# Ids spread by a product, norm scaling on two engines, and the attention norm's inverse root as one power

### Which function is being tuned?

```python
x = embed[tokens] + _PE[None, :, :]
for i in range(L):                      # L = 2
    h = _ln(x, ln1_s[i], ln1_b[i])
    h = _scan_attn(h, ...)              # q, k, v; causal convolution of k and v; gated scan
    x = x + h
    h = _ln(x, ln2_s[i], ln2_b[i])
    x = x + jax.nn.gelu(h @ ff1_k[i] + ff1_b[i]) @ ff2_k[i] + ff2_b[i]
h = _ln(x, lnf_s, lnf_b) @ out_k + out_b
...
# inside _scan_attn
o = jnp.einsum('bhsd,bhsde->bhse', q, attn)
nrm = jnp.linalg.norm(o, axis=3, keepdims=True)
o = o / jnp.maximum(nrm, EPS)
...
h = h + attention(layernorm(h));  h = h + ffn(layernorm(h))
```

### What was edited?

1. The token ids come as one row of 4 KB, are cast on VectorE, and spread to all partitions by a product with a row of ones. The one-hot comparison reads that product in PSUM. The partition numbers come from an iota on GpSimd. The table is loaded in two parts, the embedding first, and the identity comes in one DMA with the columns.
2. In each layer norm of the tower VectorE scales two of the four tiles and ScalarE the other two, with a shift that VectorE computes first.
3. The attention norm's inverse root is a power on GpSimd (step norm_pow, tiles of 128x32), and a copy on VectorE spreads it; before, it was a seed with three Newton steps on VectorE.
4. ORDER and KEEP_BUSY are new lists throughout: 52 of the constant products in place of 86, and of zeros in place of ones. The steps of the attention norm and of the start stand in other places.

```diff
     def sync_setup(sp):
-        load_ids(sp, 0)
+        sp.dma_start(ids[:], a["token_ids"].unsqueeze(0)).then_inc(ids_in, 16)
+        sp.dma_start(columns[:], a["columns"]).then_inc(columns_in, 16)
         sp.dma_start(raw_kvq[:], a["raw_kvq"]).then_inc(raw_in, 16)
-        load_ids(sp, 1)
         sp.dma_start(taps[:].rearrange("p h t -> p (h t)"), a["taps"]).then_inc(taps_in, 16)
...
     def scalar_setup(act):
-        act.dma_start(table[:], a["table"]).then_inc(table_in, 16)
-        act.dma_start(columns[:], a["columns"]).then_inc(columns_in, 16)
-        act.dma_start(ident[:], a["ident"]).then_inc(table_in, 16)
+        act.dma_start(embed[:].rearrange("p v d -> p (v d)"), a["embed"]).then_inc(embed_in, 16)
+        act.dma_start(pos[:].rearrange("p c d -> p (c d)"), a["pos"]).then_inc(pos_in, 16)
         act.dma_start(masks[:], a["masks"]).then_inc(masks_in, 16)
...
+        if step == "ids":
+            dve.wait_ge(ids_in, 16)
+            dve.tensor_copy(ids_row[s][:], ids[:, s, :]).then_inc(prep, 1)
+        elif step == "hot":
...
             for v in range(VC):
-                dve.tensor_scalar(hot[s][:, v, :], ids[s][:], number[:, v:v + 1], None, ALU.is_equal)\
-                    .then_inc(begun, 1)
+                dve.tensor_scalar(hot[s][:, v, :], bank("ids", s)[:], number[:, v:v + 1], None, ALU.is_equal)\
+                    .then_inc(prep, 1)
...
+        if step == "spread":
+            pe.wait_ge(prep, prep_at["ids", s])
+            pe.matmul(claim(pe, "ids", s)[:], one_row[:], ids_row[s][:], start=True, stop=True).then_inc(pe_begun, 1)
...
         elif step == "xn":
             dve.wait_ge(ln_rstd[s], l + 1)
-            for j in range(J):
+            dve.scalar_tensor_tensor(out=shift[s][:], in0=mv[s][:, J // 2:J, 0], scalar=-1.0,
+                                     in1=rstd[s][:, J // 2:J], op0=ALU.mult, op1=ALU.mult).then_inc(xn_made[s], 1)
+            for j in range(J // 2):
                 ins = dve.tensor_scalar(xn[s][:, j, :], x[s][:, j, :], mv[s][:, j, 0:1], rstd[s][:, j:j + 1],
                                         ALU.subtract, ALU.mult)
...
+        elif step == "xn":
+            act.wait_ge(xn_made[s], 2 * l + 1)
+            for j in range(J // 2, J):
+                ins = act.activation(xn[s][:, j, :], x[s][:, j, :], ACT.Identity,
+                                     bias=shift[s][:, j - J // 2:j - J // 2 + 1], scale=rstd[s][:, j:j + 1])
+            ins.then_inc(ln_act[s], 1)
...
         elif step == "chain":
             dve.tensor_tensor(m2[s][:], bank("sum", s, l)[:, 0:J * HEADS], floor[s][:], ALU.max)\
-                .then_inc(g, 1)
-            dve.wait_ge(g, k + 1)
-            dve.tensor_scalar(mh[s][:], m2[s][:], -0.5, None, ALU.mult).then_inc(g, 1)
-            dve.tensor_scalar(y[s][:].bitcast(I32), m2[s][:].bitcast(I32), -0.5, RSQRT_SEED,
-                              ALU.mult, ALU.add).then_inc(g, 1)
-            for n in range(3):
-                dve.wait_ge(g, k + 3 + 3 * n)
-                dve.tensor_tensor(yy[s][:], y[s][:], y[s][:], ALU.mult).then_inc(g, 1)
-                dve.wait_ge(g, k + 4 + 3 * n)
-                dve.tensor_tensor(yy[s][:], yy[s][:], mh[s][:], ALU.mult).then_inc(g, 1)
-                dve.wait_ge(g, k + 5 + 3 * n)
-                if n < 2:
-                    dve.scalar_tensor_tensor(out=y[s][:], in0=yy[s][:], scalar=1.5, in1=y[s][:],
-                                             op0=ALU.add, op1=ALU.mult).then_inc(g, 1)
-                else:
...
+                .then_inc(norm_step[s], 1)
+        elif step == "norm_spread":
+            dve.wait_ge(norm_rstd[s], l + 1)
+            dve.tensor_copy(sq[s][:], y[s][:].unsqueeze(2).to_broadcast([P, J * HEADS, HD])).then_inc(norm_step[s], 1)
...
+        elif step == "norm_pow":
+            pool.wait_ge(norm_step[s], 2 * l + 1)
+            pool.tensor_tensor(y[s][:], m2[s][:], minus_half[:], ALU.pow).then_inc(norm_rstd[s], 1)
...
-                pe.matmul(bank(*name)[:, 0:P], ones[:], ones[:], start=True, stop=True)
+                pe.matmul(bank(*name)[:, 0:P], zeros[:], zeros[:], start=True, stop=True)
```

The first steps of ORDER, before and after:

```diff
-    ("hot", 0, 0, 0), ("q_bias", 0, 0, 0, 7), ("q_high", 0, 0, 0), ("q_add", 0, 0, 0), ("q_low", 0, 0, 0),
-    ("hot", 1, 0, 0), ("look", 0, 0, 0, 4), ("look", 1, 0, 0, 3), ("kv_bias", 0, 0, 0, 2), ("embed", 0, 0, 0),
-    ("stats", 0, 0, 0), ("kv_high", 0, 0, 0), ("embed", 1, 0, 0), ("pow", 0, 0, 0), ("kv_add", 0, 0, 0),
...
+    ("ids", 0, 0, 0), ("spread", 0, 0, 0, 0), ("ids", 1, 0, 0), ("spread", 1, 0, 0, 1), ("hot", 0, 0, 0),
+    ("look", 0, 0, 0, 2), ("hot", 1, 0, 0), ("embed", 0, 0, 0), ("stats", 0, 0, 0), ("look", 1, 0, 0, 3),
+    ("embed", 1, 0, 0), ("kv_high", 0, 0, 0), ("kv_low", 0, 0, 0), ("pow", 0, 0, 0), ("xn", 0, 0, 0),
...
```

More of the change, by code:

```diff
@@ L50 @@
 GK_SLOTS, ATT_SLOTS = 2, 2
-START_UP = ("hot", "look", "kv_high", "kv_low", "kv_bias", "kv_add", "q_high", "q_low", "q_bias", "q_add", "q_parts",
+START_UP = ("ids", "spread", "hot", "look", "kv_high", "kv_low", "kv_bias", "kv_add", "q_high", "q_low", "q_bias", "q_add", "q_parts",
             "gate_spread", "f1_high", "f1_low", "f1_bias", "f1_add", "head_high", "head_low", "head_bias", "head_add")
@@ L56 @@
          "conv_out", "turn_v", "vT_out", "gate", "gate_mul", "gated", "state", "state_low", "floor", "qk", "mask",
-         "av", "apply", "norm", "sum", "chain", "unit", "unit_out", "wo", "wo_out", "f1", "gelu", "f2", "f2_out",
+         "av", "apply", "norm", "sum", "chain", "norm_pow", "norm_spread", "unit", "unit_out", "wo", "wo_out", "f1", "gelu", "f2", "f2_out",
          "head", "head_out")
 ORDER = [
-    ("hot", 0, 0, 0), ("q_bias", 0, 0, 0, 7), ("q_high", 0, 0, 0), ("q_add", 0, 0, 0), ("q_low", 0, 0, 0),
@@ L71 @@
[L71 to L80, removed]
@@ L96 @@
[L96 to L105, removed]
@@ L106 @@
[L106 to L110, removed]
@@ new lines @@
+    ("bias", 0, 0, 0), ("floor", 0, 0, 0), ("mask", 1, 0, 0), ("qk", 1, 0, 1, 5, 7, 3, 6), ("norm", 0, 0, 0),
+    ("sum", 0, 0, 0, 2), ("state", 1, 0, 0, 0), ("chain", 0, 0, 0), ("norm_pow", 0, 0, 0), ("av", 1, 0, 0, 1),
+    ("mask", 1, 0, 1), ("f1_bias", 0, 0, 0, 4), ("norm_spread", 0, 0, 0), ("unit", 0, 0, 0, 2), ("av", 1, 0, 1),
+    ("unit_out", 0, 0, 0), ("wo", 0, 0, 0, 5), ("state_low", 1, 0, 0), ("av", 1, 0, 2), ("av", 1, 0, 3),
+    ("apply", 1, 0, 0), ("wo_out", 0, 0, 0), ("stats", 0, 1, 0), ("norm", 1, 0, 0), ("sum", 1, 0, 0, 7),
@@ new lines @@
+    ("floor", 1, 0, 0), ("chain", 1, 0, 0), ("pow", 0, 1, 0), ("xn", 0, 1, 0), ("turn", 0, 1, 0, 3),
+    ("norm_pow", 1, 0, 0), ("norm_spread", 1, 0, 0), ("unit", 1, 0, 0, 6), ("high", 0, 1, 0), ("low", 0, 1, 0),
+    ("unit_out", 1, 0, 0), ("f1", 0, 0, 0, 2), ("bias", 0, 1, 0), ("w_high", 0, 1, 0), ("w_high", 0, 2, 0),
+    ("f1_add", 0, 0, 0), ("wo", 1, 0, 0, 5), ("f1", 0, 0, 1, 1), ("gelu", 0, 0, 0), ("gelu", 0, 0, 1),
+    ("w_low", 0, 0, 0), ("f1", 0, 0, 2, 0), ("f2", 0, 0, 0, 7), ("f2", 0, 0, 1), ("wo_out", 1, 0, 0),
@@ new lines @@
+    ("av", 0, 1, 0, 1), ("av", 0, 1, 1), ("av", 0, 1, 2), ("q_out", 1, 1, 0), ("qk", 1, 1, 0, 4, 3, 5, 0),
+    ("av", 0, 1, 3), ("head_high", 0, 0, 0), ("floor", 0, 1, 0), ("apply", 0, 1, 0), ("norm", 0, 1, 0),
+    ("w_high", 0, 3, 0), ("state", 1, 1, 0, 6), ("sum", 0, 1, 0, 7), ("mask", 1, 1, 0), ("state_low", 1, 1, 0),
+    ("chain", 0, 1, 0), ("qk", 1, 1, 1, 2, 4, 3, 5), ("norm_pow", 0, 1, 0), ("norm_spread", 0, 1, 0),
+    ("unit", 0, 1, 0, 1), ("unit_out", 0, 1, 0), ("wo", 0, 1, 0, 0), ("mask", 1, 1, 1), ("av", 1, 1, 0, 7),
@@ new lines @@
+    ("floor", 1, 1, 0), ("av", 1, 1, 1), ("av", 1, 1, 2), ("av", 1, 1, 3), ("apply", 1, 1, 0), ("wo_out", 0, 1, 0),
+    ("stats", 0, 3, 0), ("norm", 1, 1, 0), ("sum", 1, 1, 0, 6), ("pow", 0, 3, 0), ("xn", 0, 3, 0),
+    ("chain", 1, 1, 0), ("norm_pow", 1, 1, 0), ("norm_spread", 1, 1, 0), ("turn", 0, 3, 0, 1), ("unit", 1, 1, 0, 2),
+    ("high", 0, 3, 0), ("low", 0, 3, 0), ("f1", 0, 1, 0, 4), ("w_low", 0, 2, 0), ("unit_out", 1, 1, 0),
+    ("f1", 0, 1, 1, 3), ("wo", 1, 1, 0, 5), ("f1", 0, 1, 2, 0), ("gelu", 0, 1, 0), ("gelu", 0, 1, 1),
@@ new lines @@
+    ("r_high", 1, 1, 0), ("m", 1, 0, 1), ("r_low", 1, 1, 0), ("r_high", 1, 1, 1), ("m", 1, 1, 0, 6),
+    ("r_low", 1, 1, 1), ("b_up", 0, 1, 0, 1), ("b_up", 0, 2, 0, 4), ("m", 1, 1, 1), ("silu", 0, 1, 0),
+    ("b_low", 1, 0, 1), ("hid", 0, 1, 0), ("m_high", 1, 0, 0), ("m_low", 1, 0, 0), ("hid_high", 0, 0, 0),
+    ("m_high", 1, 1, 0), ("b_gate", 0, 2, 0, 2), ("silu", 0, 2, 0), ("m_low", 1, 1, 0), ("b_up", 0, 3, 0, 7),
+    ("attn", 1, 0, 0, 0), ("attn", 1, 1, 0, 3), ("hid_high", 0, 1, 0), ("b_gate", 0, 3, 0, 1),
@@ new lines @@
+    ("silu", 1, 2, 0), ("b_up", 1, 2, 0, 3), ("hid_low", 1, 0, 0), ("hid", 1, 1, 0), ("hid_high", 1, 1, 0),
+    ("hid_low", 1, 1, 0), ("down", 1, 0, 0, 0, 4), ("hid", 1, 2, 0), ("silu", 1, 3, 0), ("b_up", 1, 3, 0, 1),
+    ("b_up", 1, 4, 0, 5), ("hid", 1, 3, 0), ("down", 1, 1, 0), ("silu", 1, 4, 0), ("add", 0, 0, 0),
```

(130 more changed lines are left out.)

236 lines of the change are left out of this document (110 added, 126 removed).

### What does the profiler show before the change?

How to read it: one execution, slowest core, us unless ns; L and a number is a source line. 1 busy time by engine, 2 the same in 40 slices (tenths; PEclk the granted TensorE clock), 3 DMA queues, 4 the chain that set the end, 5 groups by cost and what they waited for, 6 DMA issues and landing times.

```text
span 266.5 us, 5585 instructions; the slowest of 8 cores (264.3 to 266.5 us)
## 1 busy us (share of the span) xinstructions
PE 243.8 (91%) x2274; PEld 212.0 (80%) x2274; DVE 160.0 (60%) x419; ACT 85.4 (32%) x160; POOL 55.3 (21%) x47
## 2 busy tenths in 40 slices
PE   8399899987999999789888999999999999999992
PEld 8398798776888878678877888898987889989881
DVE  0169369998556689886876557543278332483421
ACT  0302317220731641415033322503234523145250
POOL 3013000004230620021306921010010003053361
PEclk9869999999999999999999999999999999999998
DMA  7999910000000030000000000000000000000112
GB/s 105 318 324 341 334 74 2 0 2 0 2 2 2 10 150 2 0 2 1 0 2 0 0 2 2 2 0 0 2 4 0 2 0 4 0 0 2 39 39 79
DMA packets 3848, 12.37 MB, mean 46 GB/s; under 512 B 496, under 2 KB 1648, under 8 KB 3184
## 3 DMA queue, kind: packets, MB, share of 16 engines
q1 hardware_dynamic: 3248, 11.27, 13.2%
q10 hardware_dynamic: 576, 0.75, 1.1%
HBM read 10.98 MB, written 1.05 MB: 45 GB/s over the span
## 4 chain that ended last, share of the span: by engine, by line
PE 69%; DVE 19%; DMA 4%; issue 3%; POOL 2%; POOLq 1%; ACT 0%; DVEq 0%; ACTq 0%
PE ps L1566 8%; PE ps L1460 8%; PE ps L1461 7%; PE ps L1462 7%; DVE att L686 5%; DMA columns<-in_columns 4%; PE ps L1581 4%; PE ps L1071 3%; PE ps L1511 3%; PE ps L1527 3%; PE ps L853 3%; PE ps L831 2%; PE ps L937 2%; PE ps L832 2%; PE ps L833 2%
## 5 line engine op out<-in xcount | busy, mean ns | idle before, releaser
L520 POOL TENSOR_TENSOR rstd<-var,minus_half 128x4 f32<-128x4 f32 x10 | 10.2, 1018 | 103.9 <-DVE var L606 103.8
L1622 PE MATMUL ps<-ones 128*128 128x128 f32 x172 | 24.4, 292 | 3.2 <-DVE m L696 1.7
L1622 PEld LDWEIGHTS ps<-ones 128*128 128x128 f32 x172 | 22.4, 205 | 4.7 <-issue 3.4
L1283 POOL TENSOR_TENSOR hids_low<-hid,hids_high 128x512 fp32r<-128x512 f32 x12 | 15.5, 1300 | 37.2 <-ACT hids_high L1449 37.2
L686 DVE TENSOR_TENSOR att<-ps,masks 128x512 f32<-128x512 f32 x32 | 19.8, 681 | 2.3 <-PE ps L992 2.3
L1071 PE MATMUL ps<-w_f,wide 128*128 128x128 f32 x128 | 16.4, 278 | 0.4 <-issue 0.3
L1071 PEld LDWEIGHTS ps<-w_f,wide 128*128 128x128 f32 x128 | 15.3, 192 | 1.9 <-issue 1.1
L1364 DVE TENSOR_TENSOR hid<-silu,ps 128x512 f32<-128x512 f32 x12 | 8.1, 686 | 11.1 <-PE ps L1566 5.2
L613 DVE TENSOR_SCALAR xn<-x,mv,rstd 128x128 f32<-128x128 f32 x40 | 12.3, 369 | 4.1 <-POOL rstd L520 3.9
L826 ACT ACTIVATE wide<-ps,columns 128x512 f32<-128x512 f32 x16 | 10.6, 688 | 10.6 <-PE ps L833 10.5
L1264 POOL TENSOR_TENSOR brstd<-bvar,minus_half 128x4 f32<-128x4 f32 x4 | 4.0, 1009 | 47.8 <-DVE bvar L1302 47.8
(11 more groups left out here) (262 smaller groups left out, 657.4 us busy)
## 6 DMA issues: line engine op xcount, KB each, us to landing
taps<-in_taps SPq DMA_DIRECT2D x1, 1024.0 KB, 13.4
raw_wv<-in_W_vT SPq DMA_DIRECT2D x1, 1024.0 KB, 17.2
raw_wq<-in_W_q SPq DMA_DIRECT2D x1, 1024.0 KB, 20.7
wk<-in_W_kT SPq DMA_DIRECT2D x1, 1024.0 KB, 24.2
wo<-in_W_oT SPq DMA_DIRECT2D x1, 1024.0 KB, 5.9
out<-bxn SPq DMA_DIRECT2D x4, 256.0 KB, 2.4
raw_wg<-in_w_gateT SPq DMA_DIRECT2D x1, 768.0 KB, 21.9
raw_wu<-in_w_upT SPq DMA_DIRECT2D x1, 768.0 KB, 23.3
```

Of the source, the lines that this page charges most:

```text
L1283: pool.tensor_tensor(hids[1][:, halves, :], hid[:, half, :], hids[0][:, halves, :].bitcast(F32), ALU.subtract).then_inc(hid_low[s], 1)
L1622: pe.matmul(bank(*name)[:, 0:P], ones[:], ones[:], start=True, stop=True)
```

### How long did it take before?

| what | value |
|---|---|
| median of 3 runs | 268.73 us (268.54 to 268.91) |
| profiled execution: its own time | 268.59 us |
| its span (slowest core) | 266.5 us |
| TensorE busy | 243.8 us (91%) |
| VectorE busy | 160.0 us (60%) |
| ScalarE busy | 85.4 us (32%) |
| GpSimd busy | 55.3 us (21%) |

### What was expected?

The prediction took TensorE to bound the kernel once both streams have work, though not yet where the change acts. It summed 268.7 - 4.5 (start) - 2 (power) - 1 (scaling) = 261.2 us, range 256.5 to 266.0.

### What happened to the run time?

Slower: a run takes 7.5% more time than it did.

The changed kernel took 288.97 us (median of 4 runs) against 268.63 us: ratio 1.0747 (95% interval 1.0713 to 1.0782), 20 us slower. The profiled execution took 289.48 us, its span is 287.7 us.

The account below looks back on a forecast made before the run.

Parts of the forecast that it names:

- the price of the power: Attention norm's inverse root on GpSimd: 128x4 takes 1018 ns, so 128x32 was taken for about 2 us.
- 4.5 us at the start: Start of the kernel: look products earlier, less about 1 us for lower clock and the new cast and spread product; net gain.
- 1 us from sharing the layer norm's scaling: Tower layer norms: half the scaling to ScalarE saves some 0.3 us, ten times, perhaps 1 us of it on the path.
- strongest way to the other side: Power paid by the column: 128x32 takes about 8.1 us, in-order engines blocked, end near 273 us; slower: 0.07.
- net of 12 us for the four waits: In the slower case, four waits for the power add 20 us, with 8 hidden behind the other stream.
- 7.5 us of savings: In the slower case, what is saved elsewhere still comes off the time, which ends near 273 us.
- the shorter chain's 2 us: Attention norms: replacing the Newton chain by power and copy gives the path about 2 us, less than VectorE, as streams overlap.
- 9 us of freed VectorE time: Four Newton chains, about 3.1 us busy each, leave about 0.9 us each, freeing VectorE, 90% busy or more between 40 and 60 us.
- 5 to 6 us for the look products: Start: two 256 KB broadcasts out of the way and the embedding loaded first make the look products that much earlier.

### Why was the prediction wrong?

**The main cause: a power of 128x32 on GpSimd takes 5.46 us, not 2.** The changed kernel took 288.97 us, 20 us more than before; the forecast was 261.2 us, with 256.5 to 266.0 as the range. The step that failed is the price of the power that replaces three Newton steps on VectorE. The prediction took about 2 us for it, from 1018 ns for 128x4. That was a guess between two bounds (all of the 1018 ns fixed, or all by the column), put near the lower bound with no row behind it, and at that price the exchange was to save 2 us. Measured, the price is by the column: 1.01 us for 4 columns, 1.65 for 8, 5.44 for 32. The step from the maximum's end to the spread tile's end takes 27.2 us over the four norms, where it took 12.4. With the Newton steps put back the changed kernel took 272.4 us in place of 288.97, so the power is 16.6 us of the slowdown; with the power alone put into the old kernel it took 291.46 us against 269.23, a loss as large as the whole. The other 3 us or so are the rest of the change, which is slower without the power too (272.4 against 269.23 us, ratio 1.0127).

**The forecast would have missed with a power of 2 us as well.** With the power cut to 8 columns, and the other 24 roots left out, the power took 1.65 us and the kernel 270.64 us, 0.4% above before by the ratio. The gains forecast elsewhere, 4.5 us at the start and 1 us from sharing the layer norm's scaling, did not reach the end. The power is the largest of three errors in the sum, and not the only one.

**The way to slower was named and given too little.** The prediction's strongest way to the other side had this mechanism (price by the column, in-order engines blocked behind it) with 8.1 us for the power and an end near 273 us, at 7 in 100. Its net of 12 us for the four waits is not far from the 14.8 us by which the four steps grew, but by luck: the price per column was too high, 0.25 us against 0.158, and 8 us were to hide behind the other stream. It was still too low by 16 us. It kept all 7.5 us of savings, the shorter chain's 2 us among them, and none of them reached the end; and it counted no clock.

**None of the added length hid, and the clock fell with it.** TensorE waited 18.9 us in four places for the spread tile, 1.5 us before; that is 17.4 us more for steps 14.8 us longer. In the three stretches of 10 us from 40 us its granted clock was 0.81, 0.84 and 0.50, each 1.00 before. With constant products put into the four waits the time fell by 6.1 us, to 282.87 us, at an unchanged power. So a wait of TensorE costs twice here: the wait, and the work after it at the lower level. The Trainium skill (TensorE: Matmul & The Clock Gate, What's actually happening) says that the throttled state is the default and activity releases it; the trace agrees between 60 and 70 us, with 0.50 granted in and behind the wait of 5.69 us and 1.00 where constant products filled the waits. Waits are not the whole story of the clock, though. With the Newton steps back it was 0.66 between 40 and 50 us on the slowest core, and at 0.50 from 44 to 50 us, while TensorE was busy throughout. The fall came while TensorE ran sixteen products of one column each (41.68 to 43.86 us); but before the change the same sixteen ran from 31.28 us and the clock stayed at 1.00. What brought it down there is open.

**The saving on VectorE wasn't one.** The prediction counted 9 us of freed VectorE time and 2 us of it on the path. (Its terms for the old chain add up to 3.04 us; it rounded them to 3.1.) VectorE did less (155.7 us busy against 160.0), but its list has the copy of the result soon behind the maximum, so it stood idle for 19.3 us in four places until the power had ended. Time freed on an engine that must wait for the same result is not free.

**The start: right in mechanism, wrong that it carries to the end.** Predicted were 5 to 6 us for the look products and 4.5 us net. The look products began at 5.37 us against 12.12, a little more than forecast, and the maximum of stream 0's first norm started at 42.39 us against 52.52, 10 us ahead; the new order of steps has a part in that lead, too. With the Newton steps back that maximum even started at 40.31 us, 12 us ahead; yet there the first Gram product of the linear attention, from which on this kernel takes 120.1 us and the one before 119.6, began at 150.45 us against 146.86, 3.6 us behind. The lead and some more is lost between 40 and 150 us without the power having a part: TensorE waits 15.6 us for layer norm scalings where it waited 2.4 us, and its granted clock is 0.93 on the average of 80 to 150 us against 1.00. The error was to add the start's gain to the end's time as if the stages behind it, with a wholly new list and 52 constant products for 86, stayed as they were.

**The shared scaling: predicted 1 us, measured none.** In the kernel with the Newton steps back, putting the scaling whole on VectorE again gave 272.37 us against 272.4. The half-size scaling is shorter, but the shift before it, 0.15 us when free, took up to 2.30 us beside GpSimd's weight split of 2.34 us, and so the whole scaling did in the same place (3.14 us for 1.11). With three of the four splits moved away the time fell by 3.1 us, to 269.34 us, though one then held up a Newton step for 2.32 us. So the collision is part of what the start's gain was spent on. The Trainium skill (SBUF — State Buffer, Who interferes with whom) says that GpSimd and a VectorE operation in a two-port mode, or one with two SBUF inputs while GpSimd reads SBUF, take a shared pair of ports by turns, the later one wholly blocked. The trace agrees: the shift, which started 0.06 us behind the split, ended with it, and its two columns took the time of the split.

What stays open: after the splits were moved the kernel stands at the time of before (ratio 0.9998 to 1.0036) in spite of a first norm that is over 10 us ahead. How the rest divides between the new order of steps and the fewer constant products was not tried, nor was the new start by itself.

### What carries over to other kernels?

An operation's time at one size is no price for another: two sizes are needed to tell fixed cost from cost by the column, and where only one is known, both ends belong in the range. A step on the path between two in-order engines is priced by the time until its result is there, not by the busy time that it moves; what follows at once in the list waits with it. After a gain at the start, look for the point where the bounding engine becomes full, and ask whether it is reached earlier; a kernel whose first third is faster may reach it later.
